# Cross stage of a five-layer kernel: the bias products of TensorE give way to additions on VectorE and GpSimd, and two other bias products run over 128 rows

**Profile.** The page is one execution under the profiler, slowest core; times in us unless marked ns, Lnnn a source line. Parts: engine busy times, 40 slices in busy tenths (PEclk is TensorE's granted clock), DMA queues, the critical chain, the costliest instruction groups (busy, mean ns, idle before and its releaser), DMA issues. The chain is left out here.

```text
span 1414.9 us, 36612 instructions
## 1 busy us (share of the span) xinstructions
PE 1260.0 (89%) x13819; PEld 841.6 (59%) x13819; DVE 919.3 (65%) x2730; ACT 591.5 (42%) x1343; POOL 273.6 (19%) x766
## 2 busy tenths in 40 slices
PE   3999988938849997999898998799999959999998
PEld 2888876735437773444456886447888734444443
DVE  4778849976455875999423886756777645555554
ACT  2788845641234663222343554753444411111111
POOL 0222211220402330000000221434554500000000
PEclk9999998967977998999897999877999969999999
DMA  9500000000000003000000000010000000000000
GB/s 287 138 4 3 3 2 1 2 1 1 1 0 2 3 3 120 1 1 1 1 1 1 3 3 2 1 60 2 3 3 3 3 1 8 8 7 7 7 7 16
DMA packets 27076, 25.59 MB, mean 18 GB/s; under 512 B 6176, under 2 KB 22944, under 8 KB 26656
## 3 DMA queue, kind: packets, MB, share of 16 engines
q1 hardware_dynamic: 25904, 23.17, 5.5%
q10 hardware_dynamic: 1008, 0.16, 0.1%
HBM read 21.23 MB, written 2.10 MB: 16 GB/s over the span
## 5 line engine op out<-in xcount | busy, mean ns | idle before, releaser
L703 PE MATMUL ps<-kT,qTm 32*128 32x128 f32 x3200 | 252.4, 293 | 0.8 <-DVE kT L408 0.8
L671 PE MATMUL ps<-qTm,kT 32*128 32x512 f32 (+1 forms) x1024 | 250.8, 554 | 2.4 <-ACT probs L574 2.1
L703 PEld LDWEIGHTS ps<-kT,qTm 32*128 32x128 f32 x3200 | 228.3, 204 | 6.1 <-issue 2.6
L1938 PE MATMUL ps<-kv_all,ctx_all 128*128 128x512 f32 x256 | 134.1, 605 | 5.3 <-DVE kv_all L1851 5.3
L1875 ACT ACTIVATE kv_all<-ps,b_col 128x512 f32<-128x512 f32 x64 | 44.0, 687 | 215.9 <-PE ps L1916 215.9
L1916 PE MATMUL ps<-q_all,ctx_all 128*128 128x512 f32 x256 | 132.3, 599 | 0.0
L380 DVE TENSOR_REDUCE neg_max<-ps 128x8 f32<-128x1024 f32 x72 | 87.9, 1221 | 60.6 <-PE ps L703 60.6
L574 ACT ACTIVATE probs<-ps 128x1024 f32<-128x1024 f32 x72 | 73.7, 1024 | 121.0 <-PE ps L713 121.0
L1851 DVE TENSOR_SCALAR kv_all<-ps,b_col 128x512 f32<-128x512 f32 x64 | 48.0, 750 | 116.3 <-PE ps L1916 116.3
L860 PE MATMUL ps<-probs,v_wide 128*32 128x128 f32 x3200 | 116.9, 280 | 4.6 <-DVE o_sb L429 1.7
L671 PEld LDWEIGHTS ps<-qTm,kT 32*128 32x128 f32 x1024 | 85.5, 190 | 49.4 <-issue 40.2
(11 more groups left out here) (375 smaller groups left out, 2600.8 us busy)
## 6 DMA issues: line engine op xcount, KB each, us to landing
ctx_all<-in_ctx SPq DMA_DIRECT2D x4, 1024.0 KB, 10.5
ctx_all<-in_ctxT SPq DMA_DIRECT2D x2, 2048.0 KB, 10.5
x_all<-in_x SPq DMA_DIRECT2D x4, 512.0 KB, 7.0
out<-x_all SPq DMA_DIRECT2D x8, 256.0 KB, 2.3
ctx_all<-in_W1T SPq DMA_DIRECT2D x1, 1024.0 KB, 5.3
tap_w<-in_conv_wT SPq DMA_DIRECT2D x1, 768.0 KB, 7.0
w_l<-in_w SPq DMA_DIRECT2D x2, 256.0 KB, 3.4
above<-in_c_above SPq DMA_DIRECT2D x1, 256.0 KB, 3.4
```

Source lines behind the costliest of these rows:

```text
L671: nc.tensor.matmul(ps[:, bank, at:at + N], kT[rows_of(g), k, :], qTm[rows_of(g), k, 0:N], start=True, stop=False, skip_group_check=True)
L703: last = nc.tensor.matmul(dst, qTm[rows_of(g), k, 128 * i:128 * i + 128], kT[rows_of(g), k, :], start=False, stop=True, skip_group_check=True)
L1938: nc.tensor.matmul(ps[:, 4 + e % 2, :], w_down[:, c, :], hid[:, c % 4, :], start=c % 4 == 0, stop=c % 4 == 3).then_inc(sem("mo_down"), 1)
```

**Timings so far.**

| | before |
|---|---|
| median of 3 runs | 1413.39 us (1411.92 to 1414.49) |
| profiled execution: span | 1414.9 us |
| PE, DVE, ACT, POOL busy | 1260.0, 919.3, 591.5, 273.6 us |
| cross stage, 720 to 756 us of the span: PE, DVE, ACT busy | 35.41, 8.25, 14.64 of 36 us |
| cross stage: one VectorE add; one normalisation | 0.29; 0.34 us |
| depooling stage, 235 to 290 us: PE, DVE, ACT, POOL busy | 52.46, 51.11, 34.44, 15.20 of 55 us |
| convolution stage, 600 to 650 us: PE, DVE busy | 48.73, 46.68 of 50 us |
| granted TensorE clock, 686 to 720 and 720 to 756 us | 0.99, 1.00 of full speed |

**Reference program.**

```python
# src = ctx (32,128,256), tgt = layernorm(x); both masks are the 0/1 mask fk1 (32,128)
kv = (src @ W_src.T + b_src) * src_mask[..., None]      # 256 features
q  = (tgt @ W_tgt.T + b_tgt) * tgt_mask[..., None]      # 128 features
attn = softmax(q @ k.T / sqrt(16)) @ v                  # 8 heads, a later stage
out  = concat(attn, tgt) @ W_out.T + b_out
x    = x + out
```

**Patch.** The keys, values, queries and the output bias of the cross stage no longer pass through TensorE. ScalarE writes, for each batch, the bias row (256 + 128 columns, the latter times 0.25) scaled by the batch's mask; VectorE takes keys, values and queries out of PSUM with a multiplication by the mask and an addition of that row; GpSimd adds b_out to x. The two bias products left (depooling, convolution) run over 128 rows, of which 125 are zeros set at the start.

```diff
-        bias_rows = sb("bias_rows", [3, 1152], BF16)
+        bias_rows = sb("bias_rows", [128, 640], BF16)
...
-                for c in range(9):
+                for c in range(5):
                     nc.tensor.matmul(bias_spot(c), bias_parts[:, :, c], identb[:], start=True, stop=True)
...
-            for c, n in ((0, 4), (4, 4), (8, 1)):
-                nc.scalar.activation(bias_rows[:, 128 * c:128 * (c + n)], bias_spot(c, n), ACT.Copy)
+            for c, n in ((0, 1), (1, 4)):
+                nc.scalar.activation(bias_rows[0:3, 128 * c:128 * (c + n)], bias_spot(c, n), ACT.Copy)
...
-                nc.tensor.matmul(dst, onesb[0:3, :], bias_rows[:, 0:128], start=False, stop=False)
+                nc.tensor.matmul(dst, onesb[:], bias_rows[:, 0:128], start=False, stop=False)
...
-                nc.tensor.matmul(dst, onesb[0:3, :], bias_rows[:, 640:1152], start=True, stop=False)
+                nc.tensor.matmul(dst, onesb[:], bias_rows[:, 128:640], start=True, stop=False)
...
+            def take_kv(b, k):
+                dve.wait_ge(sem("cr_kv"), b + 1)
+                dve.wait_ge(sem("cr_spread"), b + 1)
+                nc.vector.scalar_tensor_tensor(kv_all[:, b, :], ps[:, 6 + k % 2, 0:256], mask_f[:, b:b + 1],
+                                               cross_add[:, k % 2, 0:256], ALU.mult, ALU.add).then_inc(sem("cr_kv_taken"), 1)
+
             def add(b, k):
                 dve.wait_ge(*after("used", b + 1))
+                dve.wait_ge(sem("cr_shifted"), b + 1)
                 nc.vector.tensor_tensor(x_all[:, b, :], x_all[:, b, :], ps[:, 4 + k % 2, 128:256],
                                         ALU.add).then_inc(sem("added"), 1)
-            steps(dve, B, [(0, norm_b), (3, add)])
+
+            def take_q(b, k):
+                nc.vector.scalar_tensor_tensor(q_all[:, b, :], ps[:, 4 + k % 2, 0:128], mask_q[:, b:b + 1],
+                                               cross_add[:, k % 2, 256:384], ALU.mult, ALU.add).then_inc(sem("cr_q"), 1)
+            steps(dve, B, [(0, norm_b), (2, take_kv), (3, add), (3, take_q)])
 
         def cross_scalar(act):
-            def take_q(b, k):
...
-            def take_kv(b, k):
...
-            steps(act, B, [(1, take_rows(act)), (2, take_kv), (3, take_q)])
+            nc.scalar.activation(cross_bias[:, 256:384], cross_bias[:, 256:384], ACT.Copy,
+                                 scale=0.25).then_inc(sem("cr_quarter"), 1)
+            act.wait_ge(sem("cr_quarter"), 1)
+
+            def spread(b, k):
+                wait_reuse(act, after("cr_q"), b, 2)
+                wait_reuse(act, after("cr_kv_taken"), b, 2)
+                nc.scalar.activation(cross_add[:, k % 2, :], cross_bias[:, 0:384], ACT.Copy,
+                                     scale=mask_f[:, bass.ts(b, 1)]).then_inc(sem("cr_spread"), 1)
+            steps(act, B, [(1, take_rows(act)), (1, spread)])
+
+        def cross_gpsimd(pool):
+
+            def shift(b, k):
+                pool.wait_ge(*after("normed", b + 1))
+                nc.gpsimd.tensor_tensor(x_all[:, b, :], x_all[:, b, :], cross_bias[:, 384:512],
+                                        ALU.add).then_inc(sem("cr_shifted"), 1)
+            steps(pool, B, [(1, shift)])
...
-                dst = ps[:, 4 + k % 2, 0:256]
-                nc.tensor.matmul(dst, onesb[0:3, :], bias_rows[:, 384:640], start=True, stop=False)
-                nc.tensor.matmul(dst, rowT[:, k % 2, :], w_tgt[:], start=False, stop=True).then_inc(sem("used"), 1)
+                nc.tensor.matmul(ps[:, 4 + k % 2, 0:256], rowT[:, k % 2, :], w_tgt[:], start=True,
+                                 stop=True).then_inc(sem("used"), 1)
...
-                dst = ps[:, 6 + k % 2, 0:256]
-                nc.tensor.matmul(dst, onesb[0:3, :], bias_rows[:, 128:384], start=True, stop=False)
                 for c in range(2):
-                    last = nc.tensor.matmul(dst, ctxT[:, c, b, :], w_src[:, c, :],
-                                            start=False, stop=c == 1)
+                    last = nc.tensor.matmul(ps[:, 6 + k % 2, 0:256], ctxT[:, c, b, :], w_src[:, c, :],
+                                            start=c == 0, stop=c == 1)
...
+            nc.gpsimd.memset(bias_rows[:], 0.0).then_inc(sem("nm3_cleared"), 1)
```

More of the change, by code:

```diff
@@ L1002, in bias_spot @@
         def bias_spot(c, n=1):
-            bank, at = ((0, 0), (0, 128), (0, 256), (0, 384), (1, 0), (1, 128), (1, 256), (1, 384), (2, 384))[c]
+            bank, at = ((0, 0), (1, 0), (1, 128), (1, 256), (1, 384))[c]
             return ps[0:3, bank, at:at + 128 * n]
@@ L1571, in cross_scalar @@
         def cross_scalar(act):
-            def take_q(b, k):
-                act.wait_ge(*after("added", b + 1))
-                nc.scalar.activation(q_all[:, b, :], ps[:, 4 + k % 2, 0:128], ACT.Copy,
-                                     scale=mask_q[:, bass.ts(b, 1)]).then_inc(sem("cr_q"), 1)
-            def take_kv(b, k):
-                act.wait_ge(sem("cr_kv"), b + 1)
-                nc.scalar.activation(kv_all[:, b, :], ps[:, 6 + k % 2, 0:256], ACT.Copy,
-                                     scale=mask_f[:, bass.ts(b, 1)]).then_inc(sem("cr_kv_taken"), 1)
@@ L1957, in build @@
         lens_i = small[:, 128:256].bitcast(I32).rearrange("p (n b) -> p n b", n=4)
-        bias_cols = sb("bias_cols", [128, 9])
-        bias_parts = sb("bias_parts", [128, 3, 9], BF16)
+        bias_cols = sb("bias_cols", [128, 5])
+        bias_parts = sb("bias_parts", [128, 3, 5], BF16)
         w_nat = k_pad[:].rearrange("p k r -> p (k r)").bitcast(F32)
@@ L1962, in build @@
         ctx_sq = sb("ctx_sq", [128, B])
+        cross_bias = sb("cross_bias", [128, 512])
+        cross_add = sb("cross_add", [128, 2, 384])
         centre = sb("centre", [128, 128])
@@ L1995, in build @@
             (b1_col[:], t_in["b1T"]), (b2_col[:], t_in["b2T"]),
+            (cross_bias[:, 0:256], t_in["b_src"].partition_broadcast(128)),
+            (cross_bias[:, 256:384], t_in["b_tgt"].partition_broadcast(128)),
+            (cross_bias[:, 384:512], t_in["b_out"].partition_broadcast(128)),
             (bias_cols[:, 0:1], t_in["b_in"].rearrange("(c p) -> p c", p=128)),
[L1997 to L2000, removed]
+            (bias_cols[:, 1:5], t_in["conv_b"].rearrange("(c p) -> p c", p=128)),
             (col("L2_b"), t_in["L2_b"].partition_broadcast(128)),
@@ L2052, in prep_gpsimd @@
             nc.gpsimd.memset(nm3[:], 0.0).then_inc(sem("nm3_cleared"), 1)
-            pool.wait_ge(sem("nm3_cleared"), 1)
+            nc.gpsimd.memset(bias_rows[:], 0.0).then_inc(sem("nm3_cleared"), 1)
+            pool.wait_ge(sem("nm3_cleared"), 2)
             pads_gpsimd(pool, 16)
@@ L2204, in build @@
                  counts=row_counts(added=1, link=6, link2=5)),
-            dict(vector=cross_vector, scalar=cross_scalar, tensor=cross_tensor,
+            dict(vector=cross_vector, scalar=cross_scalar, tensor=cross_tensor, gpsimd=cross_gpsimd,
                  counts=row_counts(added=1)),
```

**Predicted.** The prediction took TensorE to bound the cross stage, then a ScalarE and VectorE loop: 0.52 us times 31 repeats is 16 us; its sum was 1413.4 - 15.5, about 1398 us, range 1391 to 1404.

**Effect.** New time over old: 0.9844, so faster.

| | before | after |
|---|---|---|
| median | 1412.99 us (1411.92 to 1414.49, 4 runs) | 1390.01 us (1388.79 to 1391.72, 4 runs) |
| ratio of the times | | 0.9844, 95% interval 0.9825 to 0.9864 |
| profiled execution: span | 1414.9 us | 1389.1 us |
| cross stage, from ScalarE's first operation in it to its first in the next stage | 78.72 us (679.15 to 757.87) | 59.81 us (673.82 to 733.63) |
| distance of two transpositions of TensorE in that stage, steady part | 2.22 us | 1.69 us |

The account below looks back on a forecast made before the run.

Parts of the forecast that it names:

- TensorE sets the pace, and removing the products frees more than their own 0.41 us, down to 1.4 to 1.5 us: Cross stage: TensorE, 98% busy, needs 2.22 us a batch; without both bias products its floor is 1.4 to 1.5, at worst 1.81.
- The loads cannot run ahead across a 3-row product: Cross stage: weight loads held up by 3-row products explain why 256-column key products take 0.53 us each instead of 0.44.
- Then a loop through ScalarE and VectorE sets the pace, at 1.65 to 1.7 us: Cross stage: ScalarE's bias row 0.6, VectorE's key eviction 0.4, add 0.2, query eviction 0.35, hand-overs 0.1 us set each batch.
- The way to the slower side, that loop at 2.35 us a batch: Cross stage: dearer hand-overs between ScalarE and VectorE, kernel at about 1417 us; chance of slower by over 0.2%: 0.05.
- 2.22 - 1.70 = 0.52 us times 31 repeats is 16 us: Cross stage: the batch falls from 2.22 to 1.70 us, and 31 repeats of that saving give 16 us.
- The two other stages bring between nothing and 3 us: Depooling and convolution: VectorE, nearly gapless, sets the pace, so 128-row bias products bring between nothing and 3 us.
- The first ScalarE scaling gives back 0.5 us, and four fewer setup products save 0.5: Start of the new ScalarE work and setup: the first scaling may cost 0.5 us; four fewer setup products save as much.

**Why the prediction missed, and what held.**

The main cause of the gain was this: two bias products with only 3 rows stood among 128-row float32 products, on the engine that sets the pace of the cross stage. With them a batch took 2.22 us, without them (and nothing else changed) 1.41 us. Of these 0.81 us only 0.21 was the products' own streaming: with the same products over 128 rows, zeros included, and no work moved to another engine, a batch took 1.62 us and the kernel 1393.3 us, against 1390.0 with the change. The other 0.6 us was delay around them: of the five steps from start to start in a batch, four were 0.1 us longer with 3 rows, and the one from the key products to the query bias 0.2. So most of what the change brought could be had by widening alone: 20.2 us between the medians, where the change has 23.0.

- *TensorE sets the pace, and removing the products frees more than their own 0.41 us, down to 1.4 to 1.5 us.* It held: 1.41 us without them.
- *The loads cannot run ahead across a 3-row product.* The starts agree for most of it: all the delays vanish with 128 rows. In the kernel before, the weight load of the query product started 0.2 us after the bias product and only with the query product itself; with 128 rows it starts together with the bias product, 0.11 us ahead of its own. Four loads a batch came late in this way, those of the two bias products and of the two products behind them. Each made its own step about 0.1 us longer, so I estimate 0.4 of the 0.6 us for them. The other 0.2 lies ahead of the two bias products: even the load of the key bias started only 0.20 us after the transposition before it, where with 128 rows the product itself started after 0.11. The Trainium skill, page "TensorE: Matmul & The Clock Gate", section "Architectural detail: the array is 16× 32×32, not 1× 128×128", says that TensorE can pull weight loads ahead of matmuls in flight. By that rule the traces agree for neighbours of 128 rows and not for 3 against 128. The same page of the Trainium skill, section "Part 3: Packing small matmuls — row/col tiling", says that a load overlaps running matmuls only where the row groups (bands of 32 rows of the array) differ, and beside it names a background weight buffer whose loads go ahead too. Here 128-row loads ran under 128-row matmuls, the same row groups: that goes against the first sentence and would fit the second, and the measurement decides. What inside the engine causes the delay is not shown: held-back loads, and an engine that finishes one product before it begins anything for the next, would give much the same starts, and no run separates them.
- *Then a loop through ScalarE and VectorE sets the pace, at 1.65 to 1.7 us.* It held: VectorE's key eviction waits for ScalarE's masked bias row, and the next such row waits for VectorE's query eviction. That took 1.69 us, from start to start 0.71 for the bias row, 0.40 for the key eviction, 0.20 for the add and 0.38 for the query eviction. With four masked bias rows in place of two the loop was gone, a batch took 1.40 us and the kernel 1381.4 us.
- *The way to the slower side, that loop at 2.35 us a batch,* did not come: the hand-over to the key eviction took 0.10 us (bias row ended at 703.23, eviction started at 703.33) and the one back to ScalarE 0.04 (704.27 to 704.31).
- *"2.22 - 1.70 = 0.52 us times 31 repeats is 16 us" is the step that failed most.* The price of one batch was right, 0.53 us measured, but the term for the stage was too small: the stage lost 18.9 us. Measured from one of TensorE's 32 transpositions to the next, the part of 29 intervals behind the start went from 64.38 to 47.42 us, 17.0 less; at 0.53 us each that is 15.4, and 1.6 more came because TensorE ran its first batches at 1.41 us before the loop caught it. The two intervals at the start shrank from 5.60 to 4.65 us, 0.95 more; most of them ran at a granted clock of 0.50, the lower level of 1.2 GHz (682 to 686 us in the kernel before, 677 to 681 in the changed one). The end of the stage, behind the last transposition, shrank by 1.0.
- *The two other stages bring between nothing and 3 us,* and the sum counted them as nothing: the second step that failed. With their products put back on 3 rows in the changed kernel, they were 3.5 us longer; the medians, 1396.2 against 1390.0 us, lean the same way without being apart beyond their intervals. That VectorE sets the pace in their steady part was right: the convolution stage kept 3.90 us a batch and the depooling stage 1.73. Of the convolution stage's gain, 1.0 us lies before TensorE's third transposition and 0.6 behind the last; my estimate looked at the steady part alone.
- *The first ScalarE scaling gives back 0.5 us, and four fewer setup products save 0.5.* These two cancel, so the terms add up to 16.0 us and not to the 15.5 of the sum. The first transposition came 3.06 us after the stage's opening in both kernels, so the scaling delayed nothing there. The stage in which the bias rows are set up took 21.15 us instead of 21.47, 0.3 less (21.5 in every kernel here with the nine setup products, 21.1 in every one with five).

18.9 and 3.5 make 22.4 of the 23.0 us measured, and that close an agreement is partly luck. The two profiled spans differ by 25.8 us, and stages that nobody changed moved in both directions (first attention 2.6 longer, fifth 2.6 shorter). The range ended one microsecond short, at 1391. In hindsight, with the measured 18.9 us for the cross stage and the middle of my own span for the other two, the forecast would have been about 1413.4 - 18.9 - 1.5 = 1393, and a range of the same width around it would have held the 1390.

**What to carry to other kernels.**

Where a product over a few rows stands between full-size ones on a TensorE that sets the pace, try padding it with zeros to 128 rows first: here a bias product cost 0.40 us with 3 rows and 0.105 with 128. Read the distances of the starts around it, not its own duration. When its work is moved to other engines, walk the new loop of buffers in units of one batch; two buffers gave 1.69 us where four gave 1.40. When a gain a batch is multiplied up, add the first batches at the low clock and the tail, and leave the range room for them.

**What was not expected of the hardware.**

The widened products are no cheaper by their own records: the load of the 3-row product took 0.09 us and that of 128 rows 0.10 us, and the 256-column product 0.28 and 0.27 us. The difference of 0.6 us a batch shows in the distances between starts, and in part in the records of the products behind (the key products 1.13 us behind a 3-row product and 1.03 behind one of 128 rows, the query product 0.70 and 0.60).

The depooling stage starts at a low granted clock (0.54 of full speed in its first 10 us in the kernel before, 0.52 in the changed one), and how soon it rises differs between kernels. Its second 10 us, kernel before and then changed kernel (columns: window, its length, busy us of PE, PEld, DVE, ACT, POOL, granted clock, DMA share, GB/s):

```profile
235.00:245.00 10.00, 9.99 (x56) 8.27 (x56) 8.20 (x46) 5.51 (x19) 2.28 (x5) 0.78 0.01 2
```

```profile
237.00:247.00 10.00, 8.76 (x67) 7.61 (x65) 9.50 (x52) 6.45 (x22) 2.85 (x6) 0.96 0.00 0
```

The clock was 0.78 of full speed and then 0.96 in windows that begin equally far into the stage (10 us after its start at 225 and 227). With the product back on 3 rows in the changed kernel it was 0.92, so the rise is not due to the rows alone; what moves it stays open. That kernel and the kernel before run the same instructions in this stage, and it took 64.0 and 65.1 us: so some 1.1 of the 2.4 us by which the stage is shorter in the changed kernel may be the clock and not the rows.
